# Value products in pairs in odd slots, paired expert layers and other full-array products in even slots

## The diff under test

Values of two slots are issued one after the other in the odd slot. All other products with the full array move to even slots, the expert output before the hidden product, with the side projections ahead of both; the first hidden products move from slots 11, 13, 15 to 12 and 14, and the later ones from 2x-5 to 2x-4, while the output of expert x stays in slot 2x-2. Narrow transposes (row maxima, routing weights) are in odd slots. bias2 and set_acc go from slot 15 of batch c to slot 0 of batch d. ScalarE and VectorE follow the same slot numbers, and the waits on misc follow the new order of its users.

```diff
--- before.py
+++ after.py
@@ -60,11 +60,11 @@
 
 MX_UNITS = [(i, qt) for i in range(PAIRS) for qt in range(QT)]
 
-HIDDEN_SLOTS = {11 + 2 * x: x for x in range(3)}
-LATER_HIDDEN_SLOTS = {2 * x - 5: x for x in range(3, E)}
+HIDDEN_SLOTS = {12 + 2 * x: x for x in range(2)}
+LATER_HIDDEN_SLOTS = {2 * x - 4: x for x in range(2, E)}
 OUT_SLOTS = {14: 0}
 LATER_OUT_SLOTS = {2 * x - 2: x for x in range(1, E)}
-K_SLOT = {True: 2, False: 5}
+K_SLOT = {True: 2, False: 4}
 ADD_SLOTS = {4 * p + 1: p for p in range(E // 2)}
 ROUTE_STEPS = 9
 
@@ -459,10 +459,10 @@
                     low_parts(p, k_parts, k_rest, k_rest_ready, k_low_ready, k_scratch_out)
                 if p:
                     low_parts(p, q_parts, q_rest, q_rest_ready, q_low_ready, q_scratch_out)
+                if p and not p.early:
+                    low_parts(p, k_parts, k_rest, k_rest_ready, k_low_ready, k_scratch_out)
                 if c:
                     rstd(c, ln2_step, rstd2, rstd2_ready)
-                if p and not p.early:
-                    low_parts(p, k_parts, k_rest, k_rest_ready, k_low_ready, k_scratch_out)
 
             first_steps(step)
             later_steps(gp, step)
@@ -483,15 +483,13 @@
                     mm = pe.transpose(misc[:, t * P:(t + 1) * P], xn[:, t, :], eye_f[:, :])
                 mm.then_inc(xnT_mm, 1)
 
-            def project_q(p, c):
+            def project_q(p):
                 pe.wait_ge(xnT_ready, count(p, 1, 1))
-                if c:
-                    pe.wait_ge(att_n_ready, count(c, 2, 1))
                 if p.first:
                     pe.wait_ge(wq_in, 16)
                 pe.matmul(misc[:, 0:S], wq_sb[:, :], xnT[:, :], start=True, stop=True).then_inc(q_mm, 1)
 
-            def project_k(p, c):
+            def project_k(p):
                 pe.wait_ge(ctx_in[p.par], 16 * (p.turn + 1))
                 if p.early:
                     if p.first:
@@ -501,8 +499,6 @@
                     bank_x = st_bank[:, 0, :]
                 else:
                     pe.wait_ge(q_rest_ready, count(p, 1, 1))
-                    if c:
-                        pe.wait_ge(att_n_ready, count(c, 2, 2))
                     bank_x = misc[:, :]
                 pe.matmul(bank_x, wk_sb[:, :], ctx_sb[p.par][:, :], start=True, stop=True).then_inc(k_mm, 1)
 
@@ -510,7 +506,7 @@
                 if a.first:
                     pe.wait_ge(wv_in, 16)
                 if c:
-                    pe.wait_ge(att_nT_ready, count(c, 1, 1))
+                    pe.wait_ge(att_n_ready, count(c, 2, 2))
                 elif p:
                     pe.wait_ge(k_rest_ready, count(p, 1, 1))
                 for ch in range(KC):
@@ -551,7 +547,7 @@
                 for _ in range(products):
                     pe.matmul(bank_x[:, 0:P], eye_f[:, :], eye_f[:, :], start=True, stop=True)
 
-            def transpose_max(n, half, c, d):
+            def transpose_max(n, half, c):
                 pe.wait_ge(neg_max_step, count(n, 6, 3 * (half + 1)))
                 if half == 0:
                     pe.wait_ge(eye_b_set, 1)
@@ -559,8 +555,10 @@
                         pe.wait_ge(x2_ready, count(c, 1, 1))
                     else:
                         pe.wait_ge(v_ready, count(n, 1, 1))
-                elif d:
-                    pe.wait_ge(acc_set, count(d, 1, 1))
+                elif c:
+                    pe.wait_ge(att_n_ready, count(c, 2, 1))
+                else:
+                    pe.wait_ge(neg_maxT_ready, count(n, 2, 1))
                 out_t = misc[:, :].bitcast(BF16)
                 for t in range(QT):
                     mm = pe.transpose(out_t[0:M_ROWS * 2 * HALF, t * P:(t + 1) * P],
@@ -615,35 +613,33 @@
                 pe.wait_ge(att_ready, count(c, 2, hh + 1))
                 if hh == 1:
                     if p:
-                        pe.wait_ge(q_rest_ready, count(p, 1, 1))
+                        pe.wait_ge(k_rest_ready, count(p, 1, 1))
+                    elif b:
+                        pe.wait_ge(neg_maxT_ready, count(b, 2, 2))
                     else:
                         pe.wait_ge(att_n_ready, count(c, 2, 1))
-                elif p:
-                    pe.wait_ge(xnT_ready, count(p, 1, 1))
-                elif b:
-                    pe.wait_ge(neg_maxT_ready, count(b, 2, 2))
                 elif d:
                     pe.wait_ge(acc_set, count(d, 1, 1))
+                elif b:
+                    pe.wait_ge(neg_maxT_ready, count(b, 2, 1))
                 for t in range(QT):
                     for gl in range(2):
                         k = 2 * t + gl
                         mm = pe.transpose(misc[:, k * P:(k + 1) * P], att_sb[:, gl, t * P:(t + 1) * P], eye_f[:, :])
                 mm.then_inc(attT_mm, 1)
 
-            def transpose_normed(c, p):
+            def transpose_normed(c, a):
                 pe.wait_ge(att_n_ready, count(c, 2, 2))
-                if p:
-                    pe.wait_ge(k_rest_ready, count(p, 1, 1))
+                if a:
+                    pe.wait_ge(v_ready, count(a, 1, 1))
                 for t in range(QT):
                     mm = pe.transpose(misc[:, t * P:(t + 1) * P], att_n[:, t, :], eye_f[:, :])
                 mm.then_inc(att_nT_mm, 1)
 
-            def project_out(c, a):
+            def project_out(c):
                 pe.wait_ge(att_nT_ready, count(c, 1, 1))
                 if c.first:
                     pe.wait_ge(ffn_in, 16 * 6)
-                if a:
-                    pe.wait_ge(v_ready, count(a, 1, 1))
                 for t in range(QT):
                     mm = pe.matmul(misc[:, t * P:(t + 1) * P], att_nT[:, t * P:(t + 1) * P], wo_sb[:, :],
                                    start=True, stop=True)
@@ -723,46 +719,48 @@
                             keep_clock_up(2, av_bank)
                         if b and b.first and slot < 4:
                             keep_clock_up(5, av_bank)
-                        if slot < 4 and c:
+                        if d and slot == 0:
+                            bias2(d)
+                        if p and slot == 2:
+                            transpose_x(p, b)
+                        if p and slot == K_SLOT[p.early]:
+                            project_k(p)
+                        if a and slot == 6:
+                            project_v(a, p, c)
+                        if c and slot == 8:
+                            project_out(c)
+                        if c and slot == 12:
+                            gate(c)
+                        if slot % 2 and slot < 4 and c:
+                            values(c, 3, slot - 1)
                             values(c, 3, slot)
-                        if slot >= 4 and b:
+                        if slot % 2 and slot >= 4 and b:
+                            values(b, slot // 4 - 1, slot % 4 - 1)
                             values(b, slot // 4 - 1, slot % 4)
+                        if c and slot in OUT_SLOTS:
+                            expert_out(c, OUT_SLOTS[slot])
+                        if d and slot in LATER_OUT_SLOTS:
+                            expert_out(d, LATER_OUT_SLOTS[slot])
                         if c and slot in HIDDEN_SLOTS:
                             hidden(c, HIDDEN_SLOTS[slot], spare=not a)
                         if d and slot in LATER_HIDDEN_SLOTS:
                             hidden(d, LATER_HIDDEN_SLOTS[slot], spare=not a)
-                        if c and slot in OUT_SLOTS:
-                            expert_out(c, OUT_SLOTS[slot])
-                        if d and slot in LATER_OUT_SLOTS:
-                            expert_out(d, LATER_OUT_SLOTS[slot])
-                        if b and slot == 0:
-                            transpose_max(b, 1, c, d)
-                        if p and slot == 1:
-                            transpose_x(p, b)
-                        if p and slot == K_SLOT[p.early]:
-                            project_k(p, c)
-                        if c and slot == 2:
+                        if c and slot == 0:
                             transpose_heads(c, 0, p, b, d)
-                        if p and slot == 3:
-                            project_q(p, c)
+                        if b and slot == 1:
+                            transpose_max(b, 1, c)
+                        if p and slot == 2:
+                            project_q(p)
                         if c and slot == 4:
                             transpose_heads(c, 1, p, b, d)
                         if c and slot == 6:
-                            transpose_normed(c, p)
-                        if a and slot == 7:
-                            project_v(a, p, c)
-                        if c and slot == 8:
-                            project_out(c, a)
+                            transpose_normed(c, a)
                         if a and slot == 9:
-                            transpose_max(a, 0, c, None)
+                            transpose_max(a, 0, c)
                         if c and slot == 10:
```

(46 more changed lines are left out.)

## The computation

```python
x = x + tanh(g_xattn[0]) * xattn(layernorm(x), ctx, ctx, mask, W_Q, W_K, W_V, W_O)   # x (8, 256, 128), ctx (8, 512, 128)
x = x + tanh(g_ffn[0]) * moe(layernorm(x), Wg, W1, b1, W2, b2)                       # W1 (8, 128, 256), top 2 of 8
# moe: probs = softmax(x @ Wg); two largest kept, not renormalised; sum of p * (relu(x @ W1 + b1) @ W2 + b2)
```

## Where the time went without the edit

| what | value |
|---|---|
| profiled execution, span | 408.3 us |
| runs (median of 3) | 411.81 us |
| PE busy | 367.5 us (90%) |
| DVE busy | 276.1 us (68%) |
| ACT busy | 222.3 us (54%) |
| chain that ended last | PE 63%, DVE 22%, issue 8% |
| PE busy in 120 to 160 us, granted clock | 39.22 us, 1.00 |
| PE waits on DVE row_max, 100 to 320 us | 5.7 us, 11 times, longest 2.6 |
| PE waits on DVE acc, 100 to 320 us | 2.0 us, 8 times |
| PE waits on ACT probs, 100 to 320 us | 0.5 us, once |
| one weighted add, DVE acc L1030 (four for two experts) | 343 ns |

### Its profile

How to read it: one execution, slowest core, us unless ns; L and a number is a source line. 1 busy time by engine, 2 the same in 40 slices (tenths; PEclk the granted TensorE clock), 3 DMA queues, 4 the chain that set the end, 5 groups by cost and what they waited for, 6 DMA issues and landing times.

```text
span 408.3 us, 8856 instructions
## 1 busy us (share of the span) xinstructions
PE 367.5 (90%) x3057; PEld 218.1 (53%) x3057; DVE 276.1 (68%) x655; ACT 222.3 (54%) x474; POOL 46.7 (11%) x65
## 2 busy tenths in 40 slices
PE   1449989989999999999979999999999999999785
PEld 1236654334455555565535655655556555557775
DVE  5437797887787779777867688768776873232443
ACT  1100036855666656666646666666666666773432
POOL 4330012011201020112011011102100000000000
PEclk9785799999999999999999999999999999999999
DMA  6565063413222122121213031303110000000000
GB/s 185 169 211 152 4 242 111 137 31 111 78 86 68 45 85 78 64 66 54 88 43 109 0 127 50 97 13 110 40 61 2 2 15 3 1 14 2 0 15 13
DMA packets 26775, 28.37 MB, mean 69 GB/s; under 512 B 2472, under 2 KB 21808, under 8 KB 26480
## 3 DMA queue, kind: packets, MB, share of 16 engines
q1 hardware_dynamic: 26736, 27.88, 21.7%
HBM read 17.25 MB, written 10.62 MB: 68 GB/s over the span
## 4 chain that ended last, share of the span: by engine, by line
PE 63%; DVE 22%; issue 8%; DMA 2%; ACT 2%; SPq 1%; DVEq 1%; POOL 1%; ACTq 0%; POOLq 0%
PE bank L607 12%; DVE row_max L923 10%; PE ffn_bank L711 9%; PE ffn_bank L693 8%; PE st_bank L585 6%; PE mx_bank L542 5%; PE mx_bank L693 5%; DVE acc L1030 3%; PE bank L552 3%; PE st_bank L711 2%; DVE xn L909 2%; PE bank L517 2%; PE bank L630 2%; PE bank L507 1%; PE ffn_bank L542 1%
## 5 line engine op out<-in xcount | busy, mean ns | idle before, releaser
L810 ACT ACTIVATE probs<-st_bank 128x512 f32<-128x512 f32 x256 | 139.2, 599 | 50.9 <-PE st_bank L585 50.7
L923 DVE TENSOR_REDUCE row_max<-mx_bank 128x2 f32<-128x1024 f32 x107 | 130.5, 1219 | 26.4 <-PE mx_bank L542 25.7
L607 PE MATMUL bank<-probs,v_sb 128*32 128x256 f32 x1024 | 81.8, 391 | 0.3 <-ACT att_sb L817 0.3
L711 PEld LDWEIGHTS ffn_bank<-w_sb,h_sb 128*128 128x128 f32 x400 | 48.4, 191 | 23.4 <-issue 13.2
L711 PE MATMUL ffn_bank<-w_sb,h_sb 128*128 128x128 f32 x400 | 57.5, 287 | 2.3 <-DVE acc L1030 2.0
L848 ACT ACTIVATE h_sb<-ffn_bank,b_sb 128x256 f32<-128x256 f32 x86 | 36.1, 471 | 33.7 <-PE ffn_bank L693 33.7
L585 PE MATMUL st_bank<-q_stack,k_stack 50*128 50x256 bf16 x512 | 52.5, 274 | 1.2 <-ACT probs L810 0.7
L542 PE MATMUL mx_bank<-k_stack,q_stack 48*128 48x512 bf16 x214 | 42.3, 390 | 11.2 <-DVE row_max L923 5.9
L693 PE MATMUL ffn_bank<-xn2T,w_sb 128*128 128x256 f32 x172 | 48.6, 405 | 0.0
L442 POOL TENSOR_TENSOR rstd<-var_eps,minus_half 128x2 f32<-128x2 f32 x16 | 11.2, 701 | 264.5 <-DVE var_eps L902 250.4
L693 PEld LDWEIGHTS ffn_bank<-xn2T,w_sb 128*128 128x128 f32 x172 | 29.1, 189 | 19.9 <-issue 17.7
(11 more groups left out here) (95 smaller groups left out, 348.2 us busy)
## 6 DMA issues: line engine op xcount, KB each, us to landing
k_stack<-k_scratch SPq DMA_DIRECT2D x32, 192.0 KB
k_scratch<-k_parts SPq DMA_DIRECT2D x8, 384.0 KB, 2.5
q_stack<-q_scratch SPq DMA_DIRECT2D x32, 96.0 KB
ctx_sb<-in_ctxT SPq DMA_DIRECT2D x8, 256.0 KB, 2.7
k_scratch<-k_parts SPq DMA_DIRECT2D x8, 256.0 KB, 2.9
w_sb<-in_w SPq DMA_DIRECT2D x2, 1024.0 KB
q_scratch<-q_parts SPq DMA_DIRECT2D x8, 192.0 KB, 2.5
mask_sb<-in_mask SPq DMA_DIRECT2D x8, 128.0 KB, 5.0
```

The costliest lines, as they stand in the source:

```text
L607: mm = pe.matmul(av_bank[VW * jj:VW * (jj + 1), (g % 2) * S:(g % 2 + 1) * S], v_sb[b.par][:, ch, 4 * g + jj, :], probs[:, g % 2, unit, jj ...
L711: mm = pe.matmul(target[:, k * P:(k + 1) * P], h_sb[:, x_ % 4, ch, t * P:(t + 1) * P], w2_sb[:, x_, ch, :], start=(ch == 0), stop=(ch == H ...
L810: act.activation(probs[:, g % 2, u % 4, j, :], st_bank[:, j, :], ACT.Exp, scale=SCALE).then_inc(probs_ready, 1)
L923: dve.tensor_reduce(row_max[:, qt, :, i], source[:, :, :], AX_X, ALU.max).then_inc(mx_read, 1)
```

## Expected

TensorE sets the pace in full steps (39 of 40 us busy). Six full steps about +5 us, the end about +5, the step without maxima 1: sum put at +10, cut to +9, 421 us, range 409 to 431.

## Timing with the edit

Run time went up by 6.3%.

The changed kernel takes 438.15 us (median of 4 runs) against 411.62 us of the kernel before: the ratio is 1.0632, with a 95% interval of 1.0602 to 1.0661. One of the four runs, at 444.74 us, was in a slower state of the chip and does not enter the ratio. The profiled execution has a span of 436.8 us against 408.3, so 28.5 us are to be found.

What follows compares the result with a forecast made beforehand.

Steps and rivals of the forecast that it cites:

- Saving by fewer changes of array shape: TensorE in full steps: four shape changes per slot pair instead of six, about 1.9 us less per step, 0.3 from narrow transposes.
- Relu before the exponentials: ScalarE, odd slots: relu delays exponentials, next scores start 2.2 us after the hidden product; eight pairs lose 2.2 us.
- The failed step: VectorE in full steps: adds (4 x 0.34) and normalise steps before shortened slots add another 0.5 to 1.5 us.
- ScalarE's net: Full steps: eight pairs lose 2.2 us, transposes falling into the wait give back 2.6, copies behind the relu take 1.0.
- The end: Last steps: relu and signalling, 1 us, exposed for some six experts; about +5 us with one hidden product more.
- the step without maxima: The step that has no row maxima was forecast to lose 1 us.
- way to the other side: If ScalarE's chain fits better, 2.2 us saved per full step remain, 13 in six, against 5: 404 us; chance of faster 0.26.

## Looking back

### Why the prediction was right in its direction and wrong in its size

The forecast was 421 us, slower, with a range of 409 to 431; measured were 438.15 us against 411.62.

**The main cause.** In every even slot the change issues an expert's output first and the next expert's hidden product behind it. With these two calls swapped and all else of the change kept, the kernel took 411.98 us, the time of the kernel before (ratio 1.0013, 0.9988 to 1.0038). The order costs in two places. In the last steps each expert's hidden product, relu and output follow one another without other work between: 2.95 us per expert instead of 1.76. In the full steps the relu cannot start before the even slot's last layer is done and holds up the exponentials, while TensorE's output product arrives at VectorE's adds too early; the waits of TensorE in one full step rose from 1.0 to 4.8 us.

**Saving by fewer changes of array shape: right, a little too high.** Forecast were 1.9 us plus 0.3 per full step. Less its waits, a full step fell from 41.4 to 39.9 us, so 1.5 us. From start to start two chunks of value products now take 1.03 us where two single ones took 1.14 with the changes around them, and a full-array layer behind another one 0.87 to 0.90 instead of 0.96.

**Relu before the exponentials: the mechanism was right.** Forecast was that the next scores become possible 2.2 us after the hidden product. In the trace they start 2.35 us after it (238.08 to 240.43) where a copy stood between, and wait 0.42 us. Such waits come five times in a full step, 1.7 us in all. With the relu alone moved behind the exponentials the kernel took 432.68 us, 5.5 less.

**The failed step: the price of VectorE in the full steps.** Forecast were +5 us for six full steps; they took 14.8 us more. Four of them had no lower clock, and each of these took 1.5 to 2.4 us more. The forecast put ScalarE's net at 0.6 us per step (2.2 lost, 2.6 given back, 1.0 for copies; no row shows the last two) and VectorE at "another 0.5 to 1.5 us". Its +5 comes out only if that is the price for all six steps together; as a price per step the terms give 6.6 to 12.6 us. Measured are 3.1 us of waits on adds and row maxima in one such step, against 1.0 before: 2.1 us more per step. I had set the odd slot's length against ScalarE, and only in passing against VectorE, which has a row maximum of 1.22 us and then 1.25 us of adds to do in it before the next expert output may start. TensorE waited 10.6 us on the adds in all, 2.0 before.

**The end was mis-sized too.** Forecast were +5 us for the last steps and 1 for the step without maxima, measured +10.0 and +3.7. (These terms and the +5 of the full steps add up to 11; the forecast wrote 10 and cut it to 9.) The 1 us per expert was nearly right (1.19), but I counted six experts of the last step alone. Nine outputs waited on their relu, 7.9 us, as the step ahead of the last has no scores either. There the small copies for batch 7 (normalised heads, second layernorm) also queue behind the relu, two waits of 1.0 us each where there had been one of 0.5. All of TensorE's waits in this stretch come to 11.2 us against 3.6 before, which is 7.6 of the 10.0. With hidden ahead of the output in these last two steps alone the kernel took 428.77 us, 9.4 less.

**TensorE's clock was not in the forecast.** At the loop boundary VectorE pauses for 4.0 us (3.4 before), TensorE sat idle for 3.10 us (2.59 before), and the granted clock fell to half (1.2 GHz) for 10.2 us; another 3.4 us at half came in the second step. In the profile of the kernel before neither happened. Windows of 5 us of the changed kernel (PE busy, PEld, DVE, ACT, POOL, then the granted clock, DMA share, GB/s):

```profile
215.00:220.00 5.00, 1.91 (x17) 0.70 (x19) 3.88 (x12) 1.20 (x3) 1.74 (x2) 0.70 0.01 3
220.00:225.00 5.00, 4.83 (x28) 3.18 (x21) 3.14 (x7) 1.42 (x3) 0.00 (x0) 0.50 0.01 3
225.00:230.00 5.00, 4.79 (x35) 2.37 (x34) 1.78 (x3) 3.29 (x8) 1.08 (x2) 0.78 0.38 120
```

The kernel with only the last two steps swapped has the same order here and kept its clock: its fifth step took 47.29 us instead of 50.18. Its second step had 13.7 us at half clock instead of 3.4 and took 43.41 instead of 39.50. I estimate from these two pairs that a microsecond at half clock costs 0.28 to 0.38 us here, and the 13.7 us of the changed kernel 4 to 5 of the profile's 28.5. It is not the main cause: a run of the changed kernel at a mean clock of 0.968 took 437.68 us, and runs of the kernel before at 0.966 and 0.967 took 411.96 to 413.27, so at an equal clock 24 to 26 us are left. That the time at half clock follows from the longer waits is not shown.

**Why the swap only ties.** The 1.5 us that fewer shape changes save per full step do not reach the end: with the order mended, TensorE waits 2.1 us per step for VectorE's row maxima, 1.0 us on VectorE before, and the step is 42.09 against 42.39 us. The forecast's way to the other side, 404 us if ScalarE's chain fitted better than estimated, left out this second chain.

**What stays open.** The 17 us of the steps with scores are not split between relu and adds. The relu alone is worth 5.5 us; for the adds, taking them one slot earlier or ahead of the slot's row maximum made new waits on row_max (446.9 and 442.15 us), and adds ahead of the row maximum together with the later relu took 439.2 us, not to be told from the changed kernel. A further bank for the expert outputs, which would take the wait on the adds away, was not tried.

### What to carry to other kernels

When work is grouped to save switching, list for each product in the group who consumes it, and issue first the one whose consumer has the longest chain to go; the order within the group can cost more than the grouping saves. Lengthening every other slot shortens the ones between, and each engine that has a fixed share per slot must then be set against the short slot, not the mean. In a drain phase, with no other work to fill in, a product and the product that needs its activation should have an independent one between them.

### What I had not expected

- The clock. A pause of TensorE of 3.10 us came with a granted clock of 0.5 for 10.2 us; a pause of up to 2.7 us in a kernel with the same order at that place, and of 2.59 us in the kernel before, left it at 1.00. With hidden first a pause of up to 2.8 us came with 3.4 us at half. It is not the same from kernel to kernel, and one profile of each does not tell when it falls.
- Moving 1.25 us of adds by one row maximum on an engine that is 63% busy over the span cost 4 us. What it waits for in single slots set the cost; its mean load says nothing on that.
